# Layer norm's reciprocal root of the attention rows: twelve VectorE operations replaced by four on GpSimd, one of them a power

## The chip, the cores and the metric

One core of one Trainium2 chip runs the whole program. The metric is the device time of one execution in microseconds (us), as the median of several runs.

## The reference

A post-norm decoder layer over 8 sequences of 224 rows of 512 numbers: self attention with a Gaussian distance term added to the scores, then causal cross attention to a context, then a mixture of 8 experts of which each row takes two. Each of the three stages ends in the same normalisation.

```python
def _layernorm(x, axis=-1, eps=1e-05):
    m = jnp.mean(x, axis=axis, keepdims=True)
    v = jnp.var(x, axis=axis, keepdims=True)
    return (x - m) / jnp.sqrt(v + eps)
...
    x = _layernorm(x + _L0_attn_ref(x, ...), axis=-1)
    x = _layernorm(x + _L0_xattn_ref(x, ctx_1024, ctx_1024, mask_BxSxS2_bf0, ...), axis=-1)
    x = _layernorm(x + _L0_ffn_ref(x, ...), axis=-1)
    return x
```

## The kernel before

The attention part runs in 16 steps, one for each of the 8 sequences in self attention (steps 0 to 7) and then in cross attention (steps 8 to 15). A sequence's 224 query rows are two tiles of 112 partitions. A step has 16 slots, one for each head (`H`); the last step has 21 (`DRAIN`), to run empty. The order is written out by hand: `pe_step`, `act_step`, `dve_step` and `pool_step` put down what each engine does in slot n, and `sp_step` the DMAs. Engines are tied by semaphores that count up.

A head passes through the engines in this way. In slot n TensorE makes the scores of head n+1 (L504), then transposes the probabilities of head n-3 (L516), and in every fourth slot multiplies four heads by the values (L538); the rest of the slot is filled with pieces of the projections of the next step and of the output projection of two steps back (L419). It may make the scores of head n+1 only when VectorE has taken the bias and maximum of head n-1 (L797, semaphore `biased`), and transpose head n-3 only when GpSimd has normalised that head (L907 and L910, `normed`) and the transposed head n-5 has been copied out of its PSUM bank. ScalarE takes the exponential (L710), VectorE the reciprocal of the sum (L814; in cross attention also a maximum with 0.5 before it, L806), GpSimd multiplies by it. The copies out of the transposes are done by VectorE in slot n for head n-4 (L724), and by ScalarE for every fourth head (L722).

The layer norm of step i-2's rows is threaded through step i. The last piece of its output projection ends in slot `end[("o", 3)]`, which is 4 in nearly all steps (3 in the last). VectorE adds the residual (L822) and does the layer norm's 15 operations (`LN_OPS`) three a slot in the five slots 6 to 10: two `bn_stats` (L840, L841), two `bn_aggr` (L844, L845), the sum with epsilon (L848), and then `rsqrt_ops`: a first guess by integer arithmetic (L828, L829), three Newton rounds of three operations (L831, L832, L833), and minus the mean times the root (L834). All but the statistics work on 112 partitions with 2 elements each, and each waits for the one before it. ScalarE scales the rows in slot `end + 7` = 11, after that slot's exponential and copy:

```python
if before2 and n == end[("o", 3)] + 7:
    act_norm_rows(act, i - 2)
```

SyncE then stores them. GpSimd in slot 8 also adds the output bias to the residual of the step before (L918, `pool_residual`), and in steps 0, 7 and 14 it splits weights (L689). Slot 10 is also where the first half of the next step's values comes out of TensorE, and ScalarE copies it (L731).

Layer norms are done so in steps 2 to 15 for steps 0 to 13. In step 15 the rows of step 14 follow in the slots 15 to 20, and those of step 15 come after the steps, in `dve_experts`, `act_experts` and `pool_experts`: there the gating of the experts waits for the normalised rows, which are transposed (L1134) as soon as a DMA has brought them (L1077). The expert stage has a layer norm of its own with the same `rsqrt_ops` on other tiles (`m_rstd`).

Of the kernel before, what the change touches and what calls it, by code (L numbers as in the profile page):

```python
# [30 lines left out]
H, HD = 16, 32  # L31
# [31 lines left out]
STACK_DMAS = 12  # L63
LN_OPS = 15


# [115 lines left out]
def decoder_layer(nc, a, out):  # L182
    with ExitStack() as ctx:
        def sb(name, shape, dt=F32, stack=ctx):
            return stack.enter_context(nc.sbuf_tensor(name, shape, dt))

        def sem(name):
            return ctx.enter_context(nc.semaphore(name))
# [27 lines left out]
        rstd = sb("rstd", [T, NT])  # L216
        newton = sb("newton", [T, NT])
        neg_mean_rstd = sb("neg_mean_rstd", [T, NT])
# [118 lines left out]
        o_full, residual_ready, rows_added = sem("o_full"), sem("residual_ready"), sem("rows_added")  # L337
        ln_step, rows_normed, rows_stored = sem("ln_step"), sem("rows_normed"), sem("rows_stored")
        acc_in = [sem(f"acc_in{n}") for n in range(len(LOADS))]
        be_in, be_step, be_stacked = sem("be_in"), sem("be_step"), sem("be_stacked")  # L340
# [405 lines left out]
        def act_norm_rows(act, i):  # L746
            act.wait_ge(ln_step, i * LN_OPS + LN_OPS)
            for t in range(NT):
                last = nc.scalar.activation(rows[:, t, :], rows[:, t, :], ACT.Identity,
                                            bias=neg_mean_rstd[:, t:t + 1], scale=rstd[:, t:t + 1])  # L750
            last.then_inc(rows_normed, 1)

        def act_step(act, i, kinds):
            before2, before, kind, nxt = kinds
            _, end = schedule(nxt, before2)
            for n in range(H if nxt else DRAIN):
# [14 lines left out]
                if before and n == ATT_SLOT[1]:  # L771
                    attended_split(act, i - 1, before, 1, True)
                if before2 and n == end[("o", 3)] + 7:
                    act_norm_rows(act, i - 2)
                if not nxt and n == H - 2:
                    attended_split(act, i, kind, 0, True)
                if not nxt and n == end[("O", 3)] + 7:
                    act_norm_rows(act, i - 1)
# [57 lines left out]
        def dve_ln_op(dve, i, k):  # L836

            if k == 0:
                dve.wait_ge(rows_added, i * 2 + 2)
                nc.vector.bn_stats(stats[:, 0, :], rows[:, 0, :])  # L840
                last = nc.vector.bn_stats(stats[:, 1, :], rows[:, 1, :])  # L841
            elif k == 1:
                wait_alone(dve, (ln_step, i * LN_OPS + k))
                nc.vector.bn_aggr(mean_var[:, 0, :], stats[:, 0, :])  # L844
                last = nc.vector.bn_aggr(mean_var[:, 1, :], stats[:, 1, :])  # L845
            elif k == 2:
                dve.wait_ge(ln_step, i * LN_OPS + k)
                last = nc.vector.tensor_scalar(var_eps[:, :], mean_var[:, :, 1], EPS, None, ALU.add)  # L848
            else:
                dve.wait_ge(ln_step, i * LN_OPS + k)  # L850
                last = rsqrt_ops(var_eps[:, :], mean_var[:, :, 0], rstd[:, :], newton[:, :],
                                 neg_mean_rstd[:, :])[k - 3]()
            last.then_inc(ln_step, 1)

        def dve_step(dve, i, kinds):
            before2, before, kind, nxt = kinds
            _, end = schedule(nxt, before2)
            for n in range(H if nxt else DRAIN):
# [29 lines left out]
                for what, step in (("o", i - 2), ("O", i - 1)):  # L888
                    if (what, 3) in end and (what == "O" or before2) and 2 <= n - end[(what, 3)] <= 6:
                        at = n - end[(what, 3)] - 1  # L890
                        for k in range((at - 1) * 3, at * 3):
                            dve_ln_op(dve, step, k)
                if not nxt and n == H - 1:
# [21 lines left out]
        def pool_residual(pool, i, kind):  # L915
            pool.wait_ge(residual_in, i * 16 + 16)
            b = out_bias[:, 1 if cross(kind) else 0, :].rearrange("p (a b) -> p a b", a=1).broadcast_to((T, NT, D))
            nc.gpsimd.tensor_tensor(residual[:, :, :], residual[:, :, :], b, ALU.add).then_inc(residual_ready, 1)  # L918

        def pool_mask(pool, s):  # L920

# [9 lines left out]
        def pool_step(pool, i, kinds):  # L931
            before2, before, kind, nxt = kinds
            for n in range(H):
                pool_norm(pool, i, kind, n)
                for m in JOBS_AT.get((i, n), []) if isinstance(i, int) else []:
                    if JOBS[m][3] == "pool":
                        weight_lo(pool, m, "pool")
                if before and n == 8:
                    pool_residual(pool, i - 1, before)
                if nxt and cross(nxt) and n == 10:  # L940
                    pool_mask(pool, i + 1)
# [395 lines left out]
        def dve_experts(dve):  # L1337
# [90 lines left out]
            for t in range(NT):  # L1428
                dve_add_rows(dve, STEPS - 1, t)
            for k in range(LN_OPS):  # L1430
                dve_ln_op(dve, STEPS - 1, k)
                if k in (1, 3):
                    tile_split(dve, EARLY + 2 + k // 2, False)
            gate_first(0)
# [126 lines left out]
        @block.gpsimd  # L1561
        def _(pool):
            pool.wait_ge(consts_in, 16 * 7)
            nc.gpsimd.tensor_scalar(late_bias[:, :, :], late_bias[:, :, :], lam[:, 0:1], ROOT, ALU.mult, ALU.mult).then_inc(prior_ready, 1)
            steps(pool, lambda i, kinds, nxt2: pool_step(pool, i, kinds))
            pool_residual(pool, STEPS - 1, "cross")
            pool_experts(pool)

# [98 lines left out]
```

## Time and profile before

| | |
|---|---|
| three runs | 935.23, 943.75, 941.27 us; median 941.27 us |
| profiled execution | 943.09 us, of which the span from first to last instruction is 941.3 us |
| busy, share of the span | TensorE 82%, VectorE 67%, ScalarE 52%, GpSimd 39% |
| attention steps | from the start to about 707 us |
| a self step / a cross step | about 40.3 us / 38.6 us |

Engines are named PE (TensorE's matrix multiply), PEld (its weight load), DVE (VectorE), ACT (ScalarE), POOL (GpSimd) and SP. A line number says which line of the kernel issued the instruction. In the timeline, each row has the start in us from the span's start, the duration, the engine, the line, the operation, out<-in, the count, and in square brackets how long the engine sat idle before it and what ended that wait. PEclk is the share of full clock that TensorE was granted.

### The profile page before, as it was taken

The numbers are of one execution on the slowest core, as the hardware profiler recorded it, in microseconds if no ns is written. First come the engines' busy times: TensorE is split into PE (matmuls) and PEld (weight loads), VectorE is DVE, ScalarE is ACT, GpSimd is POOL, SyncE is SP. The second block draws the span as 40 slices with busy tenths as digits, with TensorE's granted clock in tenths as the row PEclk, the third lists the DMA queues.
The fourth block names the chain that finished last, engine by engine and source line by source line (L and its number), as shares of the span: only waits on it lengthen the run. The fifth ranks groups of instructions, "written<-read, shape, count | busy, mean of one in ns | idle before, by whom it ended". The sixth has DMA issues, their size and how long they took to land.

```text
span 941.3 us, 19833 instructions
## 1 busy us (share of the span) xinstructions
PE 769.6 (82%) x5662; PEld 628.0 (67%) x5663; DVE 631.5 (67%) x2406; ACT 489.0 (52%) x1518; POOL 369.1 (39%) x497
## 2 busy tenths in 40 slices
PE   5798999998999989998999989969884349999500
PEld 4687877787877767787778877847642138888400
DVE  4366687878879695878878788688876642222186
ACT  4476657565665756556466564556533403333213
POOL 0174543434354354535445354456411730000272
PEclk9798999899999998999999999999785559999855
DMA  7675374554648674554755556547118545655376
GB/s 214 149 204 162 86 195 117 171 152 109 173 106 215 172 192 104 153 140 109 163 134 136 137 119 163 158 121 208 53 63 317 190 145 158 163 170 159 126 205 223
DMA packets 76930, 146.71 MB, mean 156 GB/s; under 512 B 13666, under 2 KB 38722, under 8 KB 75618
## 3 DMA queue, kind: packets, MB, share of 16 engines
q1 hardware_dynamic: 67346, 122.08, 49.1%
q0 software_dynamic: 4480, 14.68, 4.7%
q10 hardware_dynamic: 5040, 9.18, 2.5%
q8 instruction: 30, 0.49, 0.2%
q14 instruction: 34, 0.28, 0.1%
HBM read 65.37 MB, written 36.24 MB: 108 GB/s over the span
## 4 chain that ended last, share of the span: by engine, by line
PE 44%; DVE 25%; issue 10%; DMA 6%; POOL 5%; SPq 5%; ACT 4%; DVEq 1%; ACTq 0%; POOLq 0%
PE proj_bank L419 30%; PE turn_bank L516 5%; DVE probs L797 4%; PE value_bank L538 3%; SPq L988 3%; POOL sorted_rows L1316 3%; DVE probs_t L724 3%; DVE rstd L833 3%; PE score_bank L504 2%; POOL gathered L1325 2%; PE turn_bank L1215 2%; DVE row_sum L806 2%; DVE newton L832 1%; ACT probs L710 1%; DVE qk L618 1%
## 5 line engine op out<-in xcount | busy, mean ns | idle before, releaser
L710 ACT ACTIVATE probs<-probs,neg_max 112x224 f32<-112x224 f32 (+1 forms) x512 | 229.5, 451 | 146.0 <-DVE neg_max L797 145.3
L910 POOL TENSOR_TENSOR probs<-probs,recip 112x448 f32<-112x448 f32 x128 | 119.4, 933 | 197.4 <-DVE recip L814 197.3
L907 POOL TENSOR_TENSOR probs<-probs,recip 112x112 f32<-112x112 f32 (+1 forms) x256 | 114.0, 467 | 164.5 <-DVE recip L814 164.1
L797 DVE CUSTOM_DVE_ANT_0 probs<-score_bank,late_bias 112x224 f32<-112x224 f32 (+1 forms) x384 | 126.4, 366 | 58.2 <-PE turn_bank L516 54.3
L419 PE MATMUL proj_bank<-src_x,weights 128*128 128x224 f32 x1152 | 152.3, 284 | 6.8 <-DVE weights L689 3.8
L516 PE MATMUL turn_bank<-ident,probs 112*112 112x112 f32 x896 | 133.6, 266 | 18.1 <-ACT probs_t L722 9.3
L419 PEld LDWEIGHTS proj_bank<-src_x,weights 128*128 128x128 f32 x1152 | 140.4, 198 | 9.0 <-issue 5.2
L504 PE MATMUL score_bank<-stack 96*112 96x224 f32 (+1 forms) x512 | 102.0, 282 | 24.0 <-DVE neg_max L797 24.0
L504 PEld LDWEIGHTS score_bank<-stack 96*112 96x112 f32 x512 | 83.8, 184 | 42.6 <-DVE neg_max L797 31.0
L516 PEld LDWEIGHTS turn_bank<-ident,probs 112*112 112x112 f32 x896 | 95.0, 136 | 24.8 <-issue 6.8
L419 PE MATMUL proj_bank<-experts,xt 128*128 x420 | 106.9, 405 | 0.7 <-DVE xt L1459 0.7
L724 DVE COPY probs_t<-turn_bank 112x448 f32<-112x448 f32 (+1 forms) x192 | 107.4, 560 | 0.0
L419 PE MATMUL proj_bank<-weights,attended 128*112 128x512 f32 x384 | 103.0, 408 | 0.5
L710 ACT ACTIVATION_READ_ACCUMULATOR probs<-probs,neg_max 112x1 f32 x512 | 97.0, 189 | 0.0
L419 PEld LDWEIGHTS proj_bank<-experts,xt 128*128 128x128 f32 x420 | 77.9, 192 | 16.4 <-issue 1.0
L1459 DVE TENSOR_TENSOR xt<-turn_bank,xt 128x512 fp32r<-128x512 f32 x35 | 24.2, 692 | 88.8 <-ACT xt L1281 88.8
L419 PEld LDWEIGHTS proj_bank<-weights,attended 128*112 128x112 f32 x384 | 64.1, 176 | 25.8 <-issue 5.3
L1325 POOL DMA_INDIRECT gathered<-product_rows,place x28 | 28.7, 1024 | 132.4 <-DMA product_rows<-y_out 124.1
L419 PE MATMUL proj_bank<-weights,src_x 128*112 128x512 f32 x192 | 59.4, 440 | 2.7 <-DVE qk L618 2.7
L419 PE MATMUL proj_bank<-weights,src_c 128*112 128x512 f32 x192 | 57.6, 423 | 2.0 <-DVE qk L617 2.0
L538 PE MATMUL value_bank<-probs_t,values 112*32 112x224 f32 (+1 forms) x1024 | 58.2, 347 | 1.2 <-DVE probs_t L724 1.2
L797 DVE CUSTOM_DVE_ANT_0 probs<-score_bank,mask_bias 112x112 f32<-112x112 f32 (+1 forms) x128 | 37.2, 328 | 26.9 <-PE turn_bank L516 26.6
(133 smaller groups left out, 1173.5 us busy)
## 6 DMA issues: line engine op xcount, KB each, us to landing
stack<-qk SPq DMA_DIRECT2D x384, 112.0 KB, 2.3
sorted_rows<-in_x SPq DMA_DIRECT2D x7, 1280.0 KB, 7.1
rows_x<-sorted_rows SPq DMA_DIRECT2D x35, 256.0 KB, 3.1
product_rows<-y_out ACTq DMA_DIRECT2D x35, 256.0 KB, 3.5
raw_expert<-in_experts SPq DMA_DIRECT2D x8, 1024.0 KB, 9.1
values<-values_next SPq DMA_DIRECT2D x32, 224.0 KB, 3.3
x_rows<-rows SPq DMA_DIRECT2D x15, 448.0 KB, 3.1
nat_x<-in_x SPq DMA_DIRECT2D x8, 448.0 KB, 4.1
```

Source lines behind the costliest of these rows:

```text
L419: last = nc.tensor.matmul(ps, lhs, rhs, start=first, stop=end)
L504: last = nc.tensor.matmul(score_bank[n % 2][0:T, qt * S:qt * S + w], st[:, j, 0, o + qt * T:o + qt * T + T], st[:, j, 1, o:o + w], start=T ...
L516: last = nc.tensor.transpose(turn_bank[n % 2][0:T, o:o + T], probs[:, n % P_RING, qt, kt * T:kt * T + T], ident[0:T, 0:T])
L538: last = nc.tensor.matmul(value_bank[unit][HD * j:HD * j + HD, c * S + q0:c * S + S], values[:, kt, n * HD:n * HD + HD], probs_t[:, n % T_ ...
L710: last = nc.scalar.activation(probs[:, r, qt, 0:w], probs[:, r, qt, 0:w], ACT.Exp, bias=neg_max[:, r, qt:qt + 1], scale=-1.0, accum_out=ro ...
L724: nc.vector.tensor_copy(probs_t[:, n % T_RING, 0:w], turn_bank[n % 2][0:T, 0:w]).then_inc(copied_dve, 1)
L797: last = nc.vector.tensor_tensor_reduce(probs[:, r, qt, 0:w], score_bank[n % 2][0:T, qt * S:qt * S + w], bias[:, qt, 0:w], -SCALE, -MASKED ...
L833: lambda: v.scalar_tensor_tensor(r, tmp, 1.5, r, ALU.add, ALU.mult)]
L907: last = nc.gpsimd.tensor_tensor(probs[:, r, qt, 0:w], probs[:, r, qt, 0:w], recip[:, r, qt:qt + 1].broadcast_to((T, w)), ALU.mult)
L910: last = nc.gpsimd.tensor_tensor(probs[:, r], probs[:, r], recip[:, r, :].rearrange("p (a b) -> p a b", b=1).broadcast_to((T, NT, S)), ALU ...
L988: sp.dma_start(stacks[unit][HD * role:HD * role + HD, j, :, :].bitcast(F32), qk[HD * j:HD * j + HD, planes, :].bitcast(F32)).then_inc(stac ...
L1325: nc.gpsimd.indirect_dma_start(gathered[:, t, k, :], None, products_dram[:, :], bass.IndirectOffsetOnAxis(ap=place[:, at:at + 1], axis=0)) ...
```

## The change

VectorE keeps the statistics (two steps of work in place of fifteen, in slots 6 and 7). The sum with epsilon, minus the mean, the power with exponent -0.5 and the product are four GpSimd operations on 112x2 elements, put behind slot 8's head and ahead of what else GpSimd does in that slot. ScalarE scales the rows one slot earlier, in slot 10. After the steps, the two last tile splits of VectorE that stood between the layer norm's operations now follow its statistics.

```diff
+MEASURES = 2
+POOL_LN = 4
...
-        newton = sb("newton", [T, NT])
+        neg_half = sb("neg_half", [T, NT])
+        neg_mean = sb("neg_mean", [T, NT])
...
         def act_norm_rows(act, i):
-            act.wait_ge(ln_step, i * LN_OPS + LN_OPS)
+            act.wait_ge(rstd_step, i * POOL_LN + POOL_LN)
...
-                if before2 and n == end[("o", 3)] + 7:
+                if before2 and n == end[("o", 3)] + 6:
                     act_norm_rows(act, i - 2)
...
-                if not nxt and n == end[("O", 3)] + 7:
+                if not nxt and n == end[("O", 3)] + 6:
                     act_norm_rows(act, i - 1)
...
             elif k == 1:
-                wait_alone(dve, (ln_step, i * LN_OPS + k))
+                used = [] if isinstance(i, int) and i == 0 else [(rstd_step, i * POOL_LN)]
+                wait_alone(dve, (ln_step, i * MEASURES + k), *used)
                 nc.vector.bn_aggr(mean_var[:, 0, :], stats[:, 0, :])
                 last = nc.vector.bn_aggr(mean_var[:, 1, :], stats[:, 1, :])
-            elif k == 2:
-                dve.wait_ge(ln_step, i * LN_OPS + k)
-                last = nc.vector.tensor_scalar(var_eps[:, :], mean_var[:, :, 1], EPS, None, ALU.add)
-            else:
-                dve.wait_ge(ln_step, i * LN_OPS + k)
-                last = rsqrt_ops(var_eps[:, :], mean_var[:, :, 0], rstd[:, :], newton[:, :],
-                                 neg_mean_rstd[:, :])[k - 3]()
             last.then_inc(ln_step, 1)
...
-                    if (what, 3) in end and (what == "O" or before2) and 2 <= n - end[(what, 3)] <= 6:
-                        at = n - end[(what, 3)] - 1
-                        for k in range((at - 1) * 3, at * 3):
-                            dve_ln_op(dve, step, k)
+                    if (what, 3) in end and (what == "O" or before2) and 2 <= n - end[(what, 3)] <= 3:
+                        dve_ln_op(dve, step, n - end[(what, 3)] - 2)
...
+        def pool_rstd(pool, i):
+
+            wait_alone(pool, (ln_step, i * MEASURES + MEASURES))
+            if not (isinstance(i, int) and i == 0):
+                wait_alone(pool, (rows_normed, i))
+            nc.gpsimd.tensor_scalar(var_eps[:, :], mean_var[:, :, 1], EPS, None, ALU.add).then_inc(rstd_step, 1)
+            nc.gpsimd.tensor_scalar(neg_mean[:, :], mean_var[:, :, 0], -1.0, None, ALU.mult).then_inc(rstd_step, 1)
+            pool.wait_ge(rstd_step, i * POOL_LN + 2)
+            nc.gpsimd.tensor_tensor(rstd[:, :], var_eps[:, :], neg_half[:, :], ALU.pow).then_inc(rstd_step, 1)
+            pool.wait_ge(rstd_step, i * POOL_LN + 3)
+            nc.gpsimd.tensor_tensor(neg_mean_rstd[:, :], neg_mean[:, :], rstd[:, :], ALU.mult).then_inc(rstd_step, 1)
+
...
             for n in range(H):
                 pool_norm(pool, i, kind, n)
+                if before2 and n == end[("o", 3)] + 4:
+                    pool_rstd(pool, i - 2)
+                if not nxt and n == H - 1:
+                    pool_rstd(pool, i - 1)
                 for m in JOBS_AT.get((i, n), []) if isinstance(i, int) else []:
...
-            for k in range(LN_OPS):
+            for k in range(MEASURES):
                 dve_ln_op(dve, STEPS - 1, k)
-                if k in (1, 3):
-                    tile_split(dve, EARLY + 2 + k // 2, False)
+            for t in range(EARLY + 2, 12):
+                tile_split(dve, t, False)
...
             pool_residual(pool, STEPS - 1, "cross")
+            pool_rstd(pool, STEPS - 1)
             pool_experts(pool)
```

The order of instructions is shown at three places of the loop over the self steps. Line numbers of the kernel after are 4 higher from the first moved function on. First VectorE before, from the end of slot 9's bias to the beginning of slot 10's (L797, `ISA`, is the bias with the maximum, L724 the copy of a transposed head):

```order
L797 ISA neg_max 112x1
L724 COPY probs_t<-turn_bank 112x448
L814 RECIPROCAL recip<-row_sum 112x2
L850 REGISTER_ALU
L832 SCALAR_TENSOR_TENSOR newton<-newton,var_eps 112x2
L850 REGISTER_ALU
L833 SCALAR_TENSOR_TENSOR rstd<-newton,rstd 112x2
L850 REGISTER_ALU
L831 TENSOR_TENSOR newton<-rstd 112x2
L374 ISA
L797 ISA probs,neg_max<-score_bank,late_bias 112x224
```

and the same place after:

```order
L801 ISA neg_max 112x1
L728 COPY probs_t<-turn_bank 112x448
L818 RECIPROCAL recip<-row_sum 112x2
L378 ISA
L801 ISA probs,neg_max<-score_bank,late_bias 112x224
```

Between one head's reciprocal and the next head's bias nothing is left on VectorE in slots 9 and 10. GpSimd around slot 8 of the same loop before:

```order
L910 TENSOR_TENSOR probs<-probs,recip 112x448
L916 ISA
L918 TENSOR_TENSOR residual<-residual,out_bias 112x1024
L903 REGISTER_ALU
L910 TENSOR_TENSOR probs<-probs,recip 112x448
```

and after:

```order
L906 TENSOR_TENSOR probs<-probs,recip 112x448
L378 ISA
L921 TENSOR_SCALAR var_eps<-mean_var 112x2
L922 TENSOR_SCALAR neg_mean<-mean_var 112x2
L923 ISA
L924 TENSOR_TENSOR rstd<-var_eps,neg_half 112x2
L925 REGISTER_ALU
L926 TENSOR_TENSOR neg_mean_rstd<-neg_mean,rstd 112x2
L912 ISA
L914 TENSOR_TENSOR residual<-residual,out_bias 112x1024
L899 REGISTER_ALU
L906 TENSOR_TENSOR probs<-probs,recip 112x448
```

The four operations stand between head 8 and the residual, and so ahead of head 9. ScalarE in slots 10 and 11 before:

```order
L710 ACTIVATE probs,row_sum<-probs,neg_max 112x224 x2
L731 ACTIVATE values_next<-proj_bank 112x512
L707 REGISTER_ALU
L710 ACTIVATE probs,row_sum<-probs,neg_max 112x224 x2
L722 ACTIVATE probs_t<-turn_bank 112x448
L747 ISA
L749 ACTIVATE rows<-rows,neg_mean_rstd,rstd 112x512 x2
```

and after:

```order
L714 ACTIVATE probs,row_sum<-probs,neg_max 112x224 x2
L735 ACTIVATE values_next<-proj_bank 112x512
L751 ISA
L753 ACTIVATE rows<-rows,neg_mean_rstd,rstd 112x512 x2
L711 REGISTER_ALU
L714 ACTIVATE probs,row_sum<-probs,neg_max 112x224 x2
L726 ACTIVATE probs_t<-turn_bank 112x448
```

The scaling of the rows now stands ahead of head 11's exponential and of head 7's copy.

## Rows read from the trace of the kernel before

**Rows 1.** Waits of PE, 111 to 364.5 us (steps 2 to 7): total, times, longest.

```profile
PE score_bank L504 <- DVE neg_max L797: 9.3, 6, 2.8
PE turn_bank L516 <- ACT probs_t L722: 4.7, 6, 1.1
```

**Rows 2.** Waits of PE, 364.5 to 557 us (five cross steps).

```profile
PE turn_bank L516 <- DVE probs_t L724: 5.9, 5, 1.3
...
PE turn_bank L516 <- ACT probs_t L722: 2.8, 5, 0.6
```

**Rows 3.** Waits of PE, 557 to 640 us (steps 13 and 14).

```profile
PE score_bank L504 <- DVE neg_max L797: 4.8, 4, 2.9
```

**Rows 4.** Groups of VectorE: line, tiles, count | busy us, mean ns | idle before.

```profile
L814 DVE RECIPROCAL recip<-row_sum 112x2 f32<-112x2 f32 x256 | 40.1, 157 | 3.1 <-ACT probs L710 1.9
...
L833 DVE SCALAR_TENSOR_TENSOR rstd<-newton,rstd 112x2 f32<-112x2 f32 x48 | 26.0, 542 | 1.7
L831 DVE TENSOR_TENSOR newton<-rstd 112x2 f32<-112x2 f32 x48 | 24.9, 519 | 1.6
```

**Rows 5.** Timeline of a self step, slots 9 to 12.

```profile
219.03 2.38 POOL L918 TENSOR_TENSOR residual<-residual,out_bias 112x1024 f32<-112x1024 f32 x1
219.12 2.30 DVE L831 TENSOR_TENSOR newton<-rstd 112x2 f32<-112x2 f32 x1
...
222.10 0.46 PE L504 MATMUL score_bank<-stack 96*112 96x224 f32 x2 [1.54 <-DVE neg_max L797]
...
223.03 0.57 ACT L731 ACTIVATE values_next<-proj_bank 112x512 f32<-112x512 f32 x1
...
224.72 0.48 ACT L710 ACTIVATE probs<-probs,neg_max 112x224 f32<-112x224 f32 x1 [1.12 <-DVE neg_max L797]
...
225.66 0.52 ACT L722 ACTIVATE probs_t<-turn_bank 112x448 f32<-112x448 f32 x1
...
226.09 1.51 ACT L749 ACTIVATE rows<-rows,neg_mean_rstd,rstd 112x512 f32<-112x512 f32 x2
...
226.24 0.59 PE L516 MATMUL turn_bank<-ident,probs 112*112 112x112 f32 x4 [1.04 <-ACT probs_t L722]
```

**Rows 6.** Timeline of a cross step, slots 9 to 12.

```profile
505.10 2.38 POOL L918 TENSOR_TENSOR residual<-residual,out_bias 112x1024 f32<-112x1024 f32 x1
...
505.58 1.92 DVE L806 TENSOR_SCALAR row_sum<-row_sum 112x2 f32<-112x2 f32 x1
...
507.96 0.50 PE L516 MATMUL turn_bank<-ident,probs 112*112 112x112 f32 x3 [1.28 <-DVE probs_t L724]
...
510.36 0.43 ACT L722 ACTIVATE probs_t<-turn_bank 112x336 f32<-112x336 f32 x1
...
510.84 0.50 PE L516 MATMUL turn_bank<-ident,probs 112*112 112x112 f32 x3 [0.55 <-ACT probs_t L722]
```

**Rows 7.** Stretches: length, PE, PEld, DVE, ACT, POOL busy (count), PEclk, DMA share, GB/s.

```profile
193.70:234.00 40.30, 37.55 (x314) 30.99 (x313) 32.57 (x126) 25.35 (x87) 17.27 (x17) 1.00 0.55 146
...
317.90:364.50 46.60, 40.87 (x293) 33.02 (x291) 36.77 (x122) 27.77 (x87) 23.17 (x23) 0.89 0.66 176
```

**Rows 8.** Groups of GpSimd by shape, columns as in rows 4.

```profile
L910 POOL TENSOR_TENSOR probs<-probs,recip 112x448 f32<-112x448 f32 x128 | 119.4, 933 | 197.4 <-DVE recip L814 197.3
...
L907 POOL TENSOR_TENSOR probs<-probs,recip 112x112 f32<-112x112 f32 x128 | 47.7, 373 | 164.5 <-DVE recip L814 164.1
...
L1316 POOL DMA_INDIRECT sorted_rows<-acc,place x28 | 29.6, 1057 | 44.2 <-DVE place L1418 36.0 <-issue 8.2
...
L927 POOL TENSOR_SCALAR_AFFINE_SELECT mask_bias<-mask_bias 112x448 f32<-112x448 f32 x8 | 4.5, 567 | 1.7 <-POOL mask_bias L924 1.7
```

**Rows 9.** Timeline after the steps, the layer norm of step 15's rows.

```profile
700.29 0.15 DVE L845 BATCH_NORM_AGGREGATE mean_var<-stats 112x2 f32<-112x6 f32 x1
...
704.95 1.52 ACT L749 ACTIVATE rows<-rows,neg_mean_rstd,rstd 112x512 f32<-112x512 f32 x2 [2.81 <-DVE neg_mean_rstd L834]
...
710.53 0.86 PE L1134 MATMUL turn_bank<-ident,acc 128*128 128x128 f32 x3 [2.72 <-DMA acc<-rows]
```

More of the change, by code:

```diff
@@ L338, in decoder_layer @@
         ln_step, rows_normed, rows_stored = sem("ln_step"), sem("rows_normed"), sem("rows_stored")
+        half_ready, rstd_step = sem("half_ready"), sem("rstd_step")
         acc_in = [sem(f"acc_in{n}") for n in range(len(LOADS))]
@@ L932, in pool_step @@
             before2, before, kind, nxt = kinds
+            _, end = schedule(nxt, before2)
             for n in range(H):
                 pool_norm(pool, i, kind, n)
+                if before2 and n == end[("o", 3)] + 4:
+                    pool_rstd(pool, i - 2)
+                if not nxt and n == H - 1:
+                    pool_rstd(pool, i - 1)
                 for m in JOBS_AT.get((i, n), []) if isinstance(i, int) else []:
@@ L1562, in _ @@
         def _(pool):
+            nc.gpsimd.memset(neg_half[:, :], -0.5).then_inc(half_ready, 1)
+            pool.wait_ge(half_ready, 1)
             pool.wait_ge(consts_in, 16 * 7)
```

## The prediction

> **What bounds the kernel now.** I read the waits of TensorE first, by stretches, because it is the engine that is busy most and everything in a slot ends in its scores and transposes. In the steps 2 to 7 it waited 9.3 us in six waits for VectorE's bias before it could make new scores, the longest 2.8 us, and 4.7 us in six waits for a copy by ScalarE before it could transpose [rows 1]: 14.0 us over six steps, about one wait of each kind a step. In five cross steps the same place shows 5.9 us for a copy by VectorE and 2.8 us for one by ScalarE, 1.74 us a step [rows 2]; step 14 has most of another 4.8 us [rows 3].
>
> Then the timeline of that place. In a self step GpSimd starts its residual at 219.03 and works 2.38 us. VectorE starts a Newton product of 112x2 elements at 219.12 and is through only 2.30 us later, when the residual is [rows 5]. Such a product is no work: VectorE's reciprocal of the same size takes 157 ns on average, while the products of L831 average 519 ns and L833 542 ns, 96 of them 50.9 us [rows 4]. Most of what the layer norm costs VectorE is waiting for GpSimd. Behind that product stands the bias of the next head, so TensorE's scores wait 1.54 us, until 222.10; and since everything is then late, ScalarE's copy of head 7 comes at 225.66 and the transposes of head 9 wait another 1.04 us [rows 5]. In a cross step the operation that is caught under the residual is not a Newton one but the maximum on the row sums: L806 takes 1.92 us, the copy behind it is late, and TensorE waits 1.28 and then 0.55 us [rows 6].
>
> By the Trainium skill's page "SBUF — State Buffer", section "Who interferes with whom", a VectorE instruction with two SBUF inputs, or one in a two-port mode, and a GpSimd instruction that reads SBUF exclude each other for the whole instruction. Rows 4 to 6 agree: the stretched lines are of these two kinds.
>
> The third view is the granted clock: 1.00 in the stretch of 40.30 us around that self step, 0.89 in the 46.60 us that hold the longest wait, which cost (1 - 0.89) x 46.6 = 5.1 us of full clock, at 1.2 in place of 2.4 GHz for part of it [rows 7].
>
> **The change, part by part.** *VectorE loses* the sum with epsilon and the twelve operations of each of 16 layer norms, with all their waiting. In slots 8 to 10 of a self step nothing that remains is of the kind that waits for GpSimd, so the 2.30 us of rows 5 go altogether, and VectorE is then held only by TensorE's own scores. Three Newton operations leave slot 8, two of them at over 0.5 us on average [rows 4]; I take from that that slot 9, and with it head 8 on GpSimd, comes 0.8 us earlier.
>
> *What is late next* is ScalarE. Its scaling of the rows moves ahead of head 11's exponential and head 7's copy. TensorE is through with slot 10 (and with the first half of the values) at 222.10 - 1.54 = 220.56. From there ScalarE needs the copy of the values 0.57, the rows 1.51, the exponential of two tiles 225.66 - 224.72 = 0.94 and the copy 0.52, together 3.54: head 9 can be transposed at 224.1 instead of 226.24, 2.1 us earlier [rows 5]. TensorE itself would come there 226.24 - 1.04 - 222.10 = 3.10 us after 220.56, at 223.66, so about 0.5 us of wait stay. Over six steps: 14.0 - 6 x 0.55 = 10.7 us won.
>
> In a cross step, TensorE is ready for head 8's transposes at 507.96 - 1.28 = 506.68, and the values are finished shortly before, at about 506.4. The same chain (0.57, 1.51, about 0.9, 0.43) ends at 509.8 instead of 510.84 [rows 5, 6]: 1.0 us a step, for six steps (8 to 13) 6.2 us. I assume there that VectorE, free of the Newton operations, comes to the row sums of head 9 before the residual begins, and that those of head 10 may be caught instead: behind that one stands no copy of VectorE's, as head 7's is ScalarE's, so it is covered. If that cover fails, the 1.0 us are lost.
>
> In step 14 GpSimd splits expert weights as well, and VectorE's Newton operations wait for those too. Of the 4.8 us of rows 3 I take 3; the rest comes back because GpSimd's queue is full there.
>
> *GpSimd gains* four operations. Its product takes 373 ns for 112 elements and 933 ns for 448 [rows 8]: 1.67 ns an element and 0.19 us to begin with, so 0.19 for each of the three plain ones. Two of the four wait for the one before; such a wait took 1.7 us / 8 = 0.21 [rows 8]. That is 0.57 + 0.42 = 1.0 us without the power, which no row shows. If it costs like a product the four take 1.2 us; if all four cost like the dearest small GpSimd instruction, the indirect DMA's 1.06 us [rows 8], they take 4 x 1.06 + 0.42 = 4.7, and I let the upper end be 5. I take 0.9 for the power, nearest to the indirect DMA, and so 1.9 in all.
>
> Behind them on GpSimd are the residual and head 9's product. In the self step head 9 is then done at 219.03 + 1.9 + 2.38 + 0.93 = 224.24, less the 0.8 us by which head 8 comes earlier: 223.4, before the 224.1 at which ScalarE lets TensorE go. In the cross step, where a product takes 0.9 and where I take the same 0.8, it is 505.10 + 1.9 + 2.38 + 0.9 - 0.8 = 509.5, before 509.8. So the new operations are hidden by ScalarE's chain, with 0.3 to 0.7 us to spare; the residual itself is needed much later. ScalarE's wait for the root ends before the values are copied. GpSimd also waits for the scaling of the step before, which ended about a step earlier, and VectorE's `bn_aggr` for GpSimd's last root: both cost nothing. If the cover is gone, each us above about 2.4 in all costs a us in each of 13 steps.
>
> *The clock.* With the longest waits gone I expect the drop in rows 7 to go, and the smaller ones that followed the other waits for the bias: 5 us, an estimate from the 5.1.
>
> *After the steps* the layer norm is on the path alone. Its statistics end at 700.44, the scaling starts at 704.95, and TensorE then sits idle 2.72 us for the rows [rows 9]. VectorE's two tile splits stood in between. With 1.9 us the scaling starts at 702.3: 2.6 us, and some 0.4 more since step 15's rows come a little earlier: 3 us.
>
> Sum: 10.7 + 6.2 + 3 + 5 + 3 = 27.9. The profiled execution took 943.1 (span 941.3 and 1.8 around it), so 915.2; the median of the runs lies 1.8 below the profiled one. I say 914.
>
> **The rivals.** *A, slower: the power is long.* Nothing in the trace bounds it but the row I chose. It is one mechanism in one place: residual and head 9 stand behind it. From 3.3 us on in a cross step, and from 4.7 on in a self step, head 9 is later than today. At 5 us it is done at 512.6 in the cross step against 510.84 today, six times 1.75 us; in the self steps at 226.5 against 226.24, 2 us in all; in steps 7 and 14 the weight splits add 1.5 us each; 0.5 after the steps. That is 16 us, and a wait of over 3 us in each of 13 steps would lower the clock as in rows 7, 0.5 to 2 us each, of which I take 0.6: 943.1 + 16 + 8 = 967 us.
>
> *B, no difference: the four take about 4 us.* The self steps still win 0.7 each, 4 us, the cross steps lose 0.75 each, 4.5, the end is even: 941 on the scale of the runs.
>
> *C, the lock is only moved.* In cross steps the residual catches the row sums in any case, and four more GpSimd operations in front of it can catch them too; then the copy behind them is as late as now. Rows 6 speak for it, the earlier arrival of VectorE against it. It takes the 6.2 us away: 920.
>
> By the Trainium skill's page "Perfetto Trace Analysis", section "Optimizing Scalar/DVE Operations", moving work between VectorE and GpSimd might not help because they share a port. That is C; for the self steps rows 4 and 5 say otherwise, as there the moved operations were the ones that waited.
>
> **How the numbers follow.** Forecast 0.69, C 0.13, B 0.10, A 0.08. A measurement of this kernel can tell about 1% from no change. The forecast and C lie over 1% below 941.3, but for a few hundredths where the clock or the waits give back little; B lies within: faster 0.80, same 0.12, slower 0.08. The low end has the power at a product's price, the waits of rows 1 to 3 gone but for 2 us, and 8 us of clock: 14.0 + 6 x 1.74 + 4.8 - 2 + 8 + 3.6 = 38.8, 904 and 902 for a fast set of runs. The high end goes to where a power of some 2.5 us leaves only the self steps' part, 936; A and most of B stay outside.
>
> **What would show it.** Right: the waits of scores for the bias in steps 2 to 7 near nothing; one wait a step of under 1 us at head 9's transposes, for ScalarE; four GpSimd operations of 1.2 to 2.4 us from first to last; clock 1.00 in the stretch that had 0.89; scaling after the steps some 2 us behind the statistics. Wrong: a power above 2 us, transposes that wait for GpSimd, row sums of 2 us or more with a wait for VectorE's copy behind them.

## The result, and the profile after

The kernel after takes 895.87 us (median of 4 runs, 893.98 to 901.12) against 939.19 for the kernel before on the same chip: ratio 0.955, 95% interval 0.951 to 0.959, so 4.5% or 43 us less. The forecast was 914, its range 902 to 936: the direction was right, the gain more than half as large again as forecast, and the time lies below the range. The profiled execution of after took 893.98 us, its span 892.2; that pair of profiles differs by 49.1 us, some 6 more than the medians.

To see where the time went I cut both spans at the same events: the first scores of steps 2, 8, 14 and 15. These are three windows of the attention steps before, in the columns of [rows 7], steps 2 to 7, 8 to 13 and 14:

```profile
110.55:362.09 251.54, 234.85 (x1880) 192.95 (x1878) 200.91 (x755) 156.97 (x524) 110.65 (x109) 0.96 0.58 154
362.09:594.16 232.07, 216.18 (x1830) 183.21 (x1829) 185.66 (x824) 139.66 (x495) 110.47 (x210) 1.00 0.58 138
594.16:642.97 48.81, 40.34 (x307) 31.91 (x306) 39.81 (x138) 27.29 (x91) 27.28 (x41) 0.93 0.49 134
```

and the same steps after:

```profile
107.56:336.15 228.59, 223.77 (x1879) 187.87 (x1878) 162.79 (x677) 156.92 (x524) 116.83 (x132) 1.00 0.63 169
336.15:556.99 220.84, 215.23 (x1830) 183.09 (x1829) 167.32 (x746) 139.38 (x495) 119.34 (x235) 1.00 0.61 145
556.99:602.38 45.39, 39.30 (x307) 32.88 (x306) 27.49 (x125) 27.18 (x91) 27.64 (x45) 0.92 0.55 144
```

The first number after the stretch is its length, the next TensorE's busy time. The same matmuls keep TensorE busy for 234.85 us before and 223.77 after in the steps 2 to 7: nearly all of that difference, 11.1 us, is the clock, 0.96 against 1.00, which by itself is worth (1 - 0.96) x 251.54 = 10.1 us. What is left of the length is idle time, 16.69 against 4.82, which is 11.9 us of waits. In the steps 8 to 13 the clock is alike; idle time falls from 15.89 to 5.61, 10.3 us.

| part of the span | before | after | saved | forecast |
|---|---|---|---|---|
| up to step 2, which holds no layer norm | 110.55 | 107.56 | 3.0 | 0 |
| steps 2 to 7 | 251.54 | 228.59 | 22.9 | 10.7 + 5 of clock |
| steps 8 to 13 | 232.07 | 220.84 | 11.2 | 6.2 |
| step 14 | 48.81 | 45.39 | 3.4 | 3 |
| step 15, up to the last statistics | 57.47 | 54.17 | 3.3 | 0.4 |
| from there to the scaled rows | 6.03 | 3.29 | 2.7 | 2.6 |
| the rest | 234.83 | 232.36 | 2.5 | 0 |

The five rows between the first and the last add up to 43.6 us, which is what the medians differ by.

Waits of TensorE in the steps 2 to 7 after, as in [rows 1]:

```profile
PE turn_bank L520 <- POOL probs L906: 2.5, 2, 1.8
PE proj_bank L454 <- DVE src_c L621: 1.0, 2, 0.6
PE turn_bank L520 <- ACT probs_t L726: 0.6, 3, 0.2
```

The six waits of the scores for the bias are gone, and ScalarE's shrank from 4.7 to 0.6. The two waits for GpSimd's heads, 2.5 us, are new; both are in step 7, where GpSimd also splits weights. Groups of GpSimd by shape, to set beside [rows 8]:

```profile
L924 POOL TENSOR_TENSOR rstd<-var_eps,neg_half 112x2 f32<-112x2 f32 x16 | 11.5, 716 | 1.3
...
L921 POOL TENSOR_SCALAR var_eps<-mean_var 112x2 f32<-112x2 f32 x16 | 3.7, 232 | 9.8 <-DVE mean_var L850 8.5
L922 POOL TENSOR_SCALAR neg_mean<-mean_var 112x2 f32<-112x2 f32 x16 | 3.6, 222 | 1.3
L926 POOL TENSOR_TENSOR neg_mean_rstd<-neg_mean,rstd 112x2 f32<-112x2 f32 x16 | 3.1, 195 | 1.3
```

The power takes 0.72 us. Now the place of [rows 5] in a self step after:

```profile
207.41 0.23 POOL L921 TENSOR_SCALAR var_eps<-mean_var 112x2 f32<-112x2 f32 x1
...
208.81 0.19 POOL L926 TENSOR_TENSOR neg_mean_rstd<-neg_mean,rstd 112x2 f32<-112x2 f32 x1
208.96 2.40 POOL L914 TENSOR_TENSOR residual<-residual,out_bias 112x1024 f32<-112x1024 f32 x1
...
209.09 0.60 ACT L735 ACTIVATE values_next<-proj_bank 112x512 f32<-112x512 f32 x1 [0.88 <-PE proj_bank L423]
...
209.59 1.51 ACT L753 ACTIVATE rows<-rows,neg_mean_rstd,rstd 112x512 f32<-112x512 f32 x2
209.83 0.37 PE L508 MATMUL score_bank<-stack 96*112 96x224 f32 x2
...
211.32 2.71 POOL L906 TENSOR_TENSOR probs<-probs,recip 112x448 f32<-112x448 f32 x3
...
211.93 0.52 ACT L726 ACTIVATE probs_t<-turn_bank 112x448 f32<-112x448 f32 x1
...
212.51 0.60 PE L520 MATMUL turn_bank<-ident,probs 112*112 112x112 f32 x4
```

From the first one's start to the last one's end the four operations take 209.00 - 207.41 = 1.6 us. VectorE's bias and reciprocal under the residual keep their usual 0.39 and 0.16 us, and the scores at 209.83 wait for nothing. ScalarE sat idle 0.88 us until the values were out at 209.09, and its copy is done at 212.45, just ahead of TensorE's transposes at 212.51. Behind the residual GpSimd does three heads back to back: head 9 is normalised at 211.32 + 0.93 = 212.25, 0.26 us ahead of the same transposes.

In a cross step after, in the place of [rows 6]:

```profile
474.17 2.40 POOL L914 TENSOR_TENSOR residual<-residual,out_bias 112x1024 f32<-112x1024 f32 x1
474.43 0.60 ACT L735 ACTIVATE values_next<-proj_bank 112x512 f32<-112x512 f32 x1 [0.98 <-PE proj_bank L423]
474.49 2.11 DVE L810 TENSOR_SCALAR row_sum<-row_sum 112x2 f32<-112x2 f32 x1
...
477.66 0.50 PE L520 MATMUL turn_bank<-ident,probs 112*112 112x112 f32 x3
```

The residual still catches row sums for 2.11 us, but a head later, where no copy of VectorE's stands behind them. TensorE has no wait there.

After the steps, beside [rows 9]:

```profile
656.40 0.15 DVE L850 BATCH_NORM_AGGREGATE mean_var<-stats 112x2 f32<-112x6 f32 x1
656.69 0.23 POOL L921 TENSOR_SCALAR var_eps<-mean_var 112x2 f32<-112x2 f32 x1 [8.52 <-DVE mean_var L850]
...
658.32 1.52 ACT L753 ACTIVATE rows<-rows,neg_mean_rstd,rstd 112x512 f32<-112x512 f32 x2 [1.76 <-POOL neg_mean_rstd L926]
```

The scaling starts 1.8 us behind the statistics, as forecast, in place of 4.5.

### The profile page after: what moved, and what is told of

It reads as the page before. It is cut to its first block and busy times, and to the rows that moved or that the text cites. A ratio compares the mean times of both kernels' runs of the same rounds, so it can differ in the third digit from the quotient of the medians.

```text
span 892.2 us, 19659 instructions
## 1 busy us (share of the span) xinstructions
PE 749.6 (84%) x5662; PEld 619.9 (69%) x5663; DVE 555.2 (62%) x2198; ACT 488.3 (55%) x1518; POOL 389.4 (44%) x562
## 5 line engine op out<-in xcount | busy, mean ns | idle before, releaser
L520 PE MATMUL turn_bank<-ident,probs 112*112 112x112 f32 x896 | 130.6, 262 | 10.1 <-DVE probs_t L728 3.5
L508 PE MATMUL score_bank<-stack 96*112 96x224 f32 (+1 forms) x512 | 98.8, 275 | 5.1 <-DVE neg_max L801 5.0
L423 PE MATMUL proj_bank<-weights,src_x 128*112 128x512 f32 x192 | 55.8, 418 | 2.6 <-DVE qk L622 2.6
L542 PE MATMUL value_bank<-probs_t,values 112*32 112x224 f32 (+1 forms) x1024 | 56.3, 338 | 0.6 <-ACT probs_t L726 0.6
```

Of the source, the lines that this page charges most:

```text
L423: last = nc.tensor.matmul(ps, lhs, rhs, start=first, stop=end)
L508: last = nc.tensor.matmul(score_bank[n % 2][0:T, qt * S:qt * S + w], st[:, j, 0, o + qt * T:o + qt * T + T], st[:, j, 1, o:o + w], start=T ...
L520: last = nc.tensor.transpose(turn_bank[n % 2][0:T, o:o + T], probs[:, n % P_RING, qt, kt * T:kt * T + T], ident[0:T, 0:T])
L542: last = nc.tensor.matmul(value_bank[unit][HD * j:HD * j + HD, c * S + q0:c * S + S], values[:, kt, n * HD:n * HD + HD], probs_t[:, n % T_ ...
```

## The experiments

My theory after the result: what the kernel gained is what VectorE lost by standing under GpSimd's long read of the residual, and the half clock that these stalls brought. The rivals: thirteen VectorE operations cost by their number; ScalarE's move to slot 10 brought part of it; GpSimd's queue had cover for more. "Steps 2 to 14" in what follows is the time in the profiled execution from the first score of step 2 to that of step 15, the sum of three windows as above: 532.4 us before, 494.8 after.

| kernel | median (range), us | ratio to before, 95% | steps 2 to 14 |
|---|---|---|---|
| after, again | 894.08 (892.38 to 897.57) | 0.953 [0.949, 0.957] | 494.3 |
| rows scaled in slot 11 | 895.67 (891.07 to 898.53) | 0.952 [0.945, 0.959] | 494.1 |
| before, residual behind head 13 | 916.41 (909.84 to 917.54) | 0.976 [0.969, 0.983] | 502.8 |
| after, Newton operations kept | 935.08 (931.79 to 941.26) | 0.995 [0.991, 0.998] | 529.6 |
| after, thirteen reciprocals | 905.46 (901.92 to 913.41) | 0.962 [0.956, 0.969] | 504.7 |
| after, five powers | 946.19 (944.36 to 949.00) | 1.010 [1.007, 1.013] | 540.8 |
| after, residual behind head 13 | 888.36 (885.40 to 888.61) | 0.946 [0.942, 0.951] | 489.5 |
| five powers, residual behind 13 | 935.93 (933.97 to 938.23) | 0.998 [0.995, 1.001] | 528.8 |
| residual behind 13, rows in slot 11 | 890.92 (888.09 to 893.02) | 0.948 [0.945, 0.952] | 487.4 |
| five powers, both moves | 903.04 (901.65 to 905.32) | 0.961 [0.957, 0.966] | 495.5 |
| reciprocals, residual behind 13 | 894.74 (891.38 to 902.11) | 0.955 [0.950, 0.961] | 492.2 |

**After, again.** 

> The kernel after itself, unchanged, beside the others on one chip: 894 to 901 us as before. Its first two steps show how far the start, where no layer norm runs, differs from one execution to the next: I expect the 3.7 us that step 1 was shorter in the profile of after not to belong to the change.

Measured 894.08. Over the thirteen traces step 2 begins between 106.3 and 113.8 us from the span's start, in no relation to the edits. So the 3.0 us of the table's first row are scatter of the start, not the change. Nor are the 2.5 us of its last row: in this second trace of the same kernel that part takes 236.2 us, more than in before.

**The lock without the change.** The kernel before, one line different:

```diff
-                if before and n == 8:
+                if before and n == (13 if nxt else 8):
                     pool_residual(pool, i - 1, before)
```

> The kernel before, its Newton operations all kept on VectorE, with only GpSimd's residual moved from behind head 8 to behind head 13, where no Newton operation is under way. Theory (the lock): in the trace of before nine Newton products and six row sums lie under the residual for about 2.1 us each; without it TensorE's longest waits for the bias and for VectorE's copy go, and with them most of the half clock, while the 0.4 to 0.75 us under GpSimd's products of the heads stay: 905 to 925 us. Rival (the thirteen operations cost VectorE by their number, wherever GpSimd stands): 930 to 942 us, the waits for the bias stay.

Measured 916.41, in the middle of what the lock gives. All the Newton operations are still on VectorE. Its groups in that kernel, as in [rows 4]:

```profile
L806 DVE TENSOR_SCALAR row_sum<-row_sum 112x2 f32<-112x2 f32 x128 | 26.8, 209 | 11.9 <-ACT probs L710 10.9
L833 DVE SCALAR_TENSOR_TENSOR rstd<-newton,rstd 112x2 f32<-112x2 f32 x48 | 26.1, 543 | 1.7
...
L831 DVE TENSOR_TENSOR newton<-rstd 112x2 f32<-112x2 f32 x48 | 10.0, 208 | 1.7
```

The product L831 fell from 519 to 208 ns without a change to it, L833 did not: in before it was stretched 26 times, 22 of them under GpSimd's heads and 4 under its weight splits, never under the residual. In the steps 2 to 14 this one line brings 29.7 of the 37.6 us that the whole change brings. But the run in this trace took 909.84 us, 6.6 less than the median; by the medians the line is worth 24.5 of some 43 us, which is the safer figure.

**The Newton operations kept beside the power.** In after, VectorE does all fifteen operations of the layer norm as before, the thirteen last ones into tiles of their own that nobody reads:

```diff
-                    if (what, 3) in end and (what == "O" or before2) and 2 <= n - end[(what, 3)] <= 3:
-                        dve_ln_op(dve, step, n - end[(what, 3)] - 2)
+                    if (what, 3) in end and (what == "O" or before2) and 2 <= n - end[(what, 3)] <= 6:
+                        at = n - end[(what, 3)] - 1
+                        for k in range((at - 1) * 3, at * 3):
+                            dve_ln_op(dve, step, k)
```

> The kernel after, and VectorE does its thirteen operations as before as well, in the slots 6 to 10 of every step, into tiles that nobody reads; after the steps it does not. Nothing waits for their results. Theory (the lock): VectorE is caught under the residual again, now with GpSimd's four operations in front of it: 925 to 945 us, TensorE's waits for the bias are back at some 9 us or more in the steps 2 to 7, half clock too. Rival (the gain came from the path through the root, ScalarE's earlier scaling or the order after the steps): 894 to 905 us.

Measured 935.08: nearly all of the gain is gone, though the root, ScalarE's slot and the order after the steps are as in after. The timeline of a self step of it, in the columns of [rows 5]:

```profile
218.35 2.39 POOL L927 TENSOR_TENSOR residual<-residual,out_bias 112x1024 f32<-112x1024 f32 x1
218.44 2.32 DVE L841 SCALAR_TENSOR_TENSOR rstd_v<-newton,rstd_v 112x2 f32<-112x2 f32 x1
...
222.33 0.46 PE L512 MATMUL score_bank<-stack 96*112 96x224 f32 x2 [1.77 <-DVE neg_max L805]
```

This is [rows 5] again, with a result that nobody waits for: an operation that begins 0.09 us behind the residual lasts as long as the residual, and the scores wait 1.77 us.

**The same number of operations that are not caught.** At the same places, on the same semaphore, thirteen reciprocals (the edit against the kernel with the Newton operations kept):

```diff
-                last = nc.vector.tensor_scalar(var_eps_v[:, :], mean_var[:, :, 1], EPS, None, ALU.add)
+                last = nc.vector.reciprocal(var_eps_v[:, :], mean_var[:, :, 1])
...
-                last = rsqrt_ops(var_eps_v[:, :], mean_var[:, :, 0], rstd_v[:, :], newton[:, :],
-                                 shift_v[:, :])[k - 3]()
+                last = nc.vector.reciprocal(rstd_v[:, :], var_eps_v[:, :])
```

> As the one with the thirteen operations kept, at the same places and chained by the same semaphore, but each of them a reciprocal of 112x2, which takes 0.16 us also while GpSimd works. Theory (the lock): only their own 13 x 0.16 us and the turns of the chain are added to an engine with room, 894 to 906 us, TensorE waits for no bias. Rival (thirteen operations cost by their number and their chain): as with the Newton operations, 925 to 945 us.

Measured 905.46, at the upper end of the theory's range and 10 us over after. Seven of the added reciprocals begin under the residual, and none of them takes over 0.17 us. No score waits for the bias in the steps 2 to 14, but TensorE's transposes now wait for GpSimd. From TensorE's waits in the steps 2 to 14 of that kernel (total, times, longest; L915 is a cross head, L918 a self head):

```profile
PE turn_bank L524 <- POOL probs L915: 6.9, 9, 1.8
PE turn_bank L524 <- POOL probs L918: 6.2, 7, 1.8
```

So the kind of operation is worth 30 us and their number 10, and the 10 arrive by GpSimd, whose head 9 had 0.26 us to spare. To try that, the same with the residual behind head 13:

> Thirteen reciprocals kept on VectorE, as in the run before that cost 10 us over after, and the residual behind head 13. Theory (those 10 us came about by GpSimd's queue: reciprocals of the heads a little later, and behind the four operations and the residual no slack to take it in): 887 to 894 us. Rival (thirteen operations more cost VectorE as such): 10 us above the 888 with the residual moved, 897 to 902 us.

Measured 894.74, just above the theory's range, in runs that reach from 891.38 to 902.11. In the steps 2 to 14 it takes 492.2, which is 2.7 above the same kernel without the reciprocals (489.5); with the residual in its old place the reciprocals cost 504.7 - 494.6 = 10.1 there (494.6 is the mean of after's two profiles). So in the traces some three quarters of the price were GpSimd's full queue. The medians say less: of the 10 us, 3.8 remain over the kernel with both moves (below), which ran on the same chip, and 6.4 over the one with the residual moved, which ran on another; and the run in the trace took 891.38. That the queue is a good part of the price is shown, its share is not.

**The residual moved in after.**

> The kernel after, with the residual behind head 13 as in the kernel before with its residual moved. With that run, before and after it makes a table of two by two. If the lock under the residual is what both edits take away, they don't add: 13 to 15 us below that run's 916 come from the Newton operations that GpSimd's products still caught, and some 2 to 7 us below after, from the waits of TensorE for GpSimd's heads in steps 7 and 14 (2.5 and 2.6 us there): 888 to 895 us. If they are two separate gains they add: 896 - 24 = 872 us.

Measured 888.36. The two edits do not add: the move is worth 24.5 us without the change and 5.7 with it. They take away largely the same thing. With the residual out of the way the change still brings 13.3 us in the steps 2 to 14 (502.8 against 489.5); what it takes away there is mainly, as L833 suggests, what stood under GpSimd's heads and weight splits. Of the 5.7, the traces show 5.3 us, nearly all in steps 7 and 14, where GpSimd also splits weights: 226.5 us in the steps 2 to 7 and 42.1 in step 14, against 228.6 and 45.4. Every run of this kernel took less than every run of after (at most 888.61 against at least 892.38), so this version beats both.

**ScalarE's move.** after with the rows scaled at `end + 7` again.

> The kernel after, with ScalarE's scaling of the rows back at end + 7, behind slot 11's exponential and head 7's copy. Theory (all that counts is that VectorE no longer stands under GpSimd): ScalarE has time in either slot, 892 to 902 us, ratio to after within 1%. Rival (part of the gain is that ScalarE's scaling moved into a slot where it has room): some 0.5 to 1 us of wait in each of 13 steps comes back, 903 to 912 us, and the wait of TensorE's transposes for ScalarE's copy returns.

Measured 895.67, and 494.1 us in the steps 2 to 14: the move to slot 10 brings nothing by itself. Together with the residual's move:

> The kernel after with both moves: the residual behind head 13 and the scaling of the rows at end + 7. Theory: with one power the root is there long before either slot, so as with the residual alone, 885 to 891 us. Rival (in slot 11 the scaling holds up what follows on ScalarE): 893 us or more.

Measured 890.92, on another chip than the 888.36; the ratios to before, 0.948 and 0.946, can't be told apart.

**GpSimd's cover.** In after, four more powers:

```diff
-POOL_LN = 4
+POOL_LN = 8
...
-            pool.wait_ge(rstd_step, i * POOL_LN + 3)
+            for m in range(4):
+                nc.gpsimd.tensor_tensor(pow_again[:, m, :], var_eps[:, :], neg_half[:, :], ALU.pow).then_inc(rstd_step, 1)
+            pool.wait_ge(rstd_step, i * POOL_LN + 7)
```

> The kernel after, with the power taken five times (four of them into tiles that nobody reads), so that GpSimd's operations take some 1.6 + 4 x 0.72 = 4.5 us a layer norm. Theory (GpSimd's queue behind head 8 is the path now: in the trace of after the normalised head 9 is ready 0.3 us before TensorE takes it): of the 2.9 us more, some 2.6 are waited for in each of 13 steps, 34 us, and half clock on top: 920 to 945 us, with TensorE's transposes waiting for GpSimd. Rival (the cover that the prediction worked out, 0.3 to 0.7 us below a total of 1.9, so 2.2 to 2.6 in all): 13 x 1.9 to 2.3, 25 to 30 us, 915 to 925 us, and with more cover than that below 910.

Measured 946.19, slower than before by 1% and a us above the theory's range. The four more powers took 2.64 us together, so the total is 4.2, and TensorE waits 2.4 to 2.6 us a step for GpSimd's heads, and more in steps 7 and 14. The price is above the wait. The window of one self step of this kernel:

```profile
190.08:231.34 41.26, 38.65 (x314) 32.43 (x313) 26.78 (x112) 25.69 (x87) 21.12 (x26) 0.96 0.55 143
```

and of one of after:

```profile
181.81:219.03 37.22, 37.02 (x314) 31.19 (x313) 26.74 (x112) 25.57 (x87) 18.51 (x22) 1.00 0.59 159
```

The step is 4.04 us longer: 2.4 of idle time, and 1.63 because TensorE's matmuls ran slower at a granted clock of 0.96. Then with the residual out of the way:

> Five powers and the residual behind head 13. Theory (GpSimd's queue): the 2.9 us of the powers stand where the 2.4 us of the residual stood, so TensorE waits some 0.2 to 0.5 us a step: 893 to 903 us. Rival (the powers cost as such, by ScalarE's wait for the root or by what they hold up on VectorE): as with five powers alone, 920 us or more.

Measured 935.93 in place of 893 to 903: my theory failed here. TensorE waits nearly as long, 2.0 to 2.2 us a step, but for ScalarE. The timeline of a self step of it:

```profile
216.77 2.64 POOL L927 TENSOR_TENSOR pow_again<-var_eps,neg_half 112x2 f32<-112x2 f32 x4
...
219.49 0.20 POOL L929 TENSOR_TENSOR neg_mean_rstd<-neg_mean,rstd 112x2 f32<-112x2 f32 x1
...
219.72 1.52 ACT L754 ACTIVATE rows<-rows,neg_mean_rstd,rstd 112x512 f32<-112x512 f32 x2 [1.93 <-POOL neg_mean_rstd L929]
...
222.08 0.52 ACT L727 ACTIVATE probs_t<-turn_bank 112x448 f32<-112x448 f32 x1
...
222.65 0.59 PE L521 MATMUL turn_bank<-ident,probs 112*112 112x112 f32 x4 [2.13 <-ACT probs_t L727]
```

ScalarE's scaling, now in slot 10, waits 1.93 us for the late root, and the exponential and the copy behind it are late. With five powers two queues were late at once, so taking away one showed only the other. Both taken away:

> Five powers, the residual behind head 13 and the scaling of the rows at end + 7. New theory after five powers with the residual moved came out at 936, where TensorE waited 2.0 us or more a step for ScalarE's copy: the late root is waited for by ScalarE's scaling in slot 10, and behind it stand head 11's exponential and head 7's copy. In slot 11, behind both, the root is there in time: 888 to 900 us. Rival (the powers hold up something else, on GpSimd's queue or on VectorE): 915 us or more.

Measured 903.04, 3 us above the theory's range and far below the rival's. TensorE's waits for ScalarE in the steps 2 to 14 fall from 29.4 to 0.2 us, so the cause is shown, and only the size was missed. The 12.1 us over the kernel with one power and both moves are 8.1 in the steps 2 to 14 (about half of them in steps 7 and 14, where GpSimd is full) and some 4 elsewhere, of which about 2.6 are the four powers on the path after the steps. I had left both out.

## Why the prediction was right in direction and too small

**What bounds the kernel: right.** The stretched Newton products, and in the cross steps the row sums under the residual, were the cause. The Newton operations kept, 935, against the reciprocals, 905, show it by themselves, and the residual moved in the kernel before shows that the place alone is enough for more than half of it.

**Self steps, waits: right.** Forecast 10.7, measured 11.9 us of idle time. Of the 14.0 us of [rows 1], 13.4 went: I had left 0.55 us a step, 3.3 in all, to ScalarE, and 0.6 stayed. Against that stand the 2.5 us of new waits for GpSimd's heads in step 7, which I had not foreseen; 1.1 us of smaller waits went as well. I started ScalarE's chain at the end of TensorE's slot 10. The values come out of TensorE within that slot: in after ScalarE copies them at 209.09, while TensorE works on the slot until 209.83. In [rows 5] the copy stood at 223.03 only because a late exponential was ahead of it.

**Cross steps: the term that failed by the same error.** Forecast 1.0 us a step, measured 10.3 / 6 = 1.7, which is the whole wait of [rows 2]. "The values are finished shortly before, at about 506.4" put the chain some 0.8 us too late: 506.55 was when ScalarE was free, not when the values were. The row sums of head 10 are caught, as I had assumed, and covered, as I had assumed. C therefore did not occur, though the lock did move: eight row sums lie under the residual in after, six in before.

**The clock: the term that was mis-sized most.** "5 us, an estimate from the 5.1" took the price of the one stretch with the longest wait for the whole. The windows above give 11.1 us in the steps 2 to 7 alone. Step 15, up to the last statistics, before and after:

```profile
642.97:700.44 57.47, 49.84 (x354) 36.92 (x353) 44.33 (x175) 29.16 (x95) 21.27 (x40) 0.91 0.40 121
602.38:656.55 54.17, 47.14 (x358) 35.48 (x356) 38.52 (x149) 29.88 (x97) 24.89 (x49) 0.97 0.45 128
```

Its busy time falls by 2.7 us, and by 1.4 in the second trace of after (48.43 at 0.94). Together that is some 13 us. In the two windows between, the busy time falls by 1.0 us each, but the granted clock does not rise there (1.00 and 1.00, 0.93 and 0.92), so these 2 us are not the clock; what they are stays open. The column of the clock could be read for every step; I priced one stretch.

**After the steps: right.** 2.7 against 2.6. The 2.5 us behind the scaled rows are not the change's, as the second trace of after shows.

**The power and its cover.** 0.72 us against 0.9 taken, 1.6 against 1.9 in all. By the plain price for elements, 0.19 + 2 x 0.0017 us, it would have been 0.2, so a product was no guide to it. The cover was overrated: "each us above about 2.4 in all costs a us in each of 13 steps" holds neither way. Spare were 0.26 us over 1.6, about 1.9, and at 4.2 the steps 2 to 14 cost 46.0 us more than after, 3.5 a layer norm. B, no difference at about 4 us, came close (946 at 4.2), and TensorE did wait for GpSimd's heads, as B has it. But B let the self steps win 0.7 us each, where 2.4 to 2.6 us of waiting stood in each, as much as before the change (14.0 / 6 = 2.3); it left out the clock; and it did not name the second queue, ScalarE waiting for the root in slot 10. That this wait ends before the values are copied held at 1.6 us (the root is there at 209.00, the copy starts at 209.09) and is wrong at 4.2.

**The range.** The waits of TensorE in the steps 2 to 14 were worth 24.6 us (11.9, 10.3 and 2.4 in the three windows) where I had 19.9, the clock some 13 where I had 5. The low end had more of the waits than came back (27.2), but only 8 us of clock. With 13 it would have come to 897, a us above the median.

By the Trainium skill's page "Perfetto Trace Analysis", section "Optimizing Scalar/DVE Operations", moving work between these two engines might not help. Here it gave 4.5%, because the moved operations were of the kind that the page "SBUF — State Buffer", section "Who interferes with whom", says wait for the whole of the other engine's instruction. The 2.32 us beside a residual of 2.39 agree with that second page.

## What to carry to other kernels

When many tiny VectorE operations last several times as long as others of their size, look at what GpSimd does at those moments: moving the one long GpSimd instruction to another slot brought more than half of what rewriting the twelve operations did, with one line. Price a stall with the clock that follows it, for every stretch and not only the worst (here 2.4 us of waiting cost 4.0). And before a result is handed to another engine, look at what stands behind its reader in that engine's order: it is late as soon as the result is.

## What the runs showed of the hardware that I had not expected

- GpSimd's power on 112x2 elements takes 0.72 us alone and 2.64 us for four in a row, while the plain operations of that size take 0.20 to 0.23 us.
- A Newton product of VectorE that takes 0.16 us by itself, begun 0.09 us behind a GpSimd residual, lasts 2.30 us in before and 2.32 us where nobody needs the result. Reciprocals of the same size under the same residual keep their 0.16 us.
- A wait of about 2.5 us in every step came with a stretch at half clock in nearly every step: with five powers the granted clock is 0.96 in the step shown, and in the steps 2 to 7 and 8 to 13 as a whole, against 1.00 with no wait. In before, where waits of 1.54 and 1.04 us stand in a self step, the step of [rows 7] is at 1.00 and the next one at 0.96.
- The start of this program scatters: step 2 begins anywhere in 7.5 us, which is a sixth of the effect studied here. The part behind the scaled rows takes 232.4 us in one trace of after and 236.2 in the other. The window of the steps 2 to 14 agrees in these two to 0.5 us (494.8 and 494.3); of every other kernel there is one trace only.
